# A two-layer transformer kernel: both mixtures of experts handed on by chunks

## What was changed

The last pair of the first mixture leaves its loop. In it each chunk's sums are copied and transposed as soon as its last product is in, into banks of their own. The sums of squares for the RMS norm are taken by ScalarE's Square with an accumulator, from PSUM; GpSimd takes the power; VectorE multiplies from PSUM, adds, takes the statistics and normalizes (before, ScalarE normalized). Transposes to features are put between the input matmuls of block 0. At the other end of the blocks, output, norm, features and logits are done by chunks inside the last block and behind it, expert 0's weights are made by matmuls and copies as in the first mixture, and the sums are opened ahead. Transposes at the kernel's end use four banks. Three matmuls into a bank that nobody reads are put before the first mixture's weights.

```diff
 
+        def norm_pow(g, S_, k, c):
+
+            g.wait_ge(S_["stat"], upto(k, c))
+            g.tensor_tensor(rs[:, ts_(c)], vh[:, ts_(c)], mhalf[:, ts_(c)], ALU.pow).then_inc(S_["rstd"], 1)
+
+        def v_norm_apply(v, S_, src, k, c):
+
+            v.wait_ge(S_["rstd"], upto(k, c))
+            for t in tiles(c):
+                last = v.tensor_scalar(XN[:, t, :], src[:, t, :], ag[:, t, 0:1], rs[:, t:t + 1], ALU.subtract, ALU.mult)
+            last.then_inc(S_["normed"], 1)
...
+            for _ in range(3):
+                pe.matmul(PS[:, 7, :], ident[:, :], HT[:, cs(0)], start=True, stop=True)
...
+            with pe.Fori(0, E0 // 2 - 1):
+                pe_pair0(pe, {})
+            pe_pair0(pe, {IT + 5: 0, IT + 7: 1, 2 * IT + 1: 2, 2 * IT + 2: 3})
+
+        def pe_pair0(pe, out_at):
...
+                if i in out_at:
+                    pe_back0(pe, out_at[i])
...
+        BACK0 = (0, 1, 2, 6)
+
+        def pe_back0(pe, c):
+            pe.wait_ge(s_oc, c + 1)
+            for j, t in enumerate(tiles(c)):
+                last = pe.transpose(PS[:, BACK0[c], P * j:P * j + P], OT[:, P * t:P * t + P], ident[:, :])
+            last.then_inc(s_ott, 1)
...
+            for i in range(2 * IT):
+                act_gelu0(a, i)
+                if i == IT + 4:
+                    act_sum0(a, 0)
+                if i == IT + 6:
+                    act_sum0(a, 1)
+            act_sq0(a, 0)
+            act_sum0(a, 2)
+            act_sq0(a, 1)
+            act_sum0(a, 3)
+            act_sq0(a, 2)
+            act_sq0(a, 3)
...
+        def act_sum0(a, c):
+
+            a.wait_ge(s_hfree, 4 + IT + M0 * (c + 1))
+            a.activation(OT[:, cs(c)], PS[:, c, :], ACT.Copy).then_inc(s_oc, 1)
+
+        def act_sq0(a, c):
+
+            a.wait_ge(s_ott, c + 1)
+            for j, t in enumerate(tiles(c)):
+                last = a.activation(OT[:, P * t:P * t + P], PS[:, BACK0[c], P * j:P * j + P], ACT.Square, accum_out=vh[:, t:t + 1])
+            last.then_inc(s_sq3, 1)
...
+        def v_moe0_out(v, chain):
+
+            def x2(c):
+                v.wait_ge(s_rs3, c + 1)
+                for j, t in enumerate(tiles(c)):
+                    last = v.scalar_tensor_tensor(out=XN[:, t, :], in0=PS[:, BACK0[c], P * j:P * j + P], scalar=rs[:, t:t + 1], in1=n2g[:, :],
+                                                  op0=ALU.mult, op1=ALU.mult)
+                chain.link(last)
+                chain.link(v.tensor_tensor(X[:, ts_(c), :], X[:, ts_(c), :], XN[:, ts_(c), :], ALU.add))
+                norm_stats(v, chain, S4, X, c, 1e-5, False)
+
+            v.sem_inc(SM["stat"], NC)
+            v.sem_inc(SM["normed"], NC)
+            x2(0)
+            for c in range(1, NC):
+                x2(c)
+                v_norm_apply(v, S4, X, 4, c - 1)
+            v_norm_apply(v, S4, X, 4, NC - 1)
...
+        def pe_back(pe, OT):
             for c in range(NC):
-                pe.wait_ge(s_oc, NC * n + c + 1)
-                if n or c:
-                    pe.wait_ge(s_y, NC * n + c)
+                pe.wait_ge(s_oc, NC + c + 1)
                 for j, t in enumerate(tiles(c)):
-                    last = pe.transpose(PS[:, 7, P * j:P * j + P], OT[:, P * t:P * t + P], ident[:, :])
+                    last = pe.transpose(PS[:, 4 + c, P * j:P * j + P], OT[:, P * t:P * t + P], ident[:, :])
...
                 else:
+                    if b == NB - 1:
+                        pe_out1(pe, 0)
                     pe_f2(pe, b, m, range(KF // 2))
                     pe_u2(pe, n + m - 1)
                     pe_f2(pe, b, m, range(KF // 2, KF))
                     if b < NB - 1:
                         pe_k(pe, b + 1, 0)
+                    else:
+                        pe_out1(pe, 1)
                 pe_t2(pe, n + m)
             if b < NB - 1:
                 pe_inputs(pe, b + 1)
             else:
+                pe_turn1(pe, 0)
+                pe_out1(pe, 2)
+                pe_logits1(pe, 0)
+                pe_turn1(pe, 1)
                 pe_u2(pe, n + NC - 1)
+                pe_logits1(pe, 1)
+                pe_out1(pe, 3)
+                pe_turn1(pe, 2)
+                pe_logits1(pe, 2)
+                pe_turn1(pe, 3)
+                pe_logits1(pe, 3)
+
+        def pe_out1(pe, c):
+
+            pe.wait_ge(s_bx2, NC * (NB - 1) + c + 1)
+            if c == 3:
+                pe.wait_ge(s_x3, 1)
+            for j in range(TPC):
+                x = pe.transpose(PS[:, c % 3, P * j:P * j + P], HT[:, CH * c + P * j:CH * c + P * j + P], ident[:, :])
+            x.then_inc(s_bxt, 1)
+
+        def pe_turn1(pe, c):
+            pe.wait_ge(SM["normed"], upto(5, c))
+            if c >= 2:
+                pe.wait_ge(SM["feat"], upto(5, c - 2))
+            for j, t in enumerate(tiles(c)):
+                x = pe.transpose(PS[:, 3 + c % 2, P * j:P * j + P], XN[:, t, :], ident[:, :])
+            x.then_inc(SM["turned"], 1)
+
+        def pe_logits1(pe, c):
+            pe.wait_ge(R1["s_in"], 16 + 16 * E1)
+            pe.wait_ge(SM["feat"], upto(5, c))
+            for t in tiles(c):
+                x = pe.matmul(PS[:, 5, E1 * t:E1 * t + E1], HT[:, P * t:P * t + P], gate1[:, :], start=True, stop=True)
+            if c == NC - 1:
+                x.then_inc(R1["s_mm"], 1)
...
+            if b == 0:
+                norm_turn(pe, S4, 4, 1, (S4["feat"], 1))
             pe_q(pe, b, 1)
             pe_k(pe, b, 1)
...
         def pe_blocks(pe):
             pe.wait_ge(s_lw[0], LW)
+            norm_turn(pe, S4, 4, 0)
             pe_q(pe, 0, 0)
             pe_k(pe, 0, 0)
...
             if b == 0:
+                act_feat4(a, 0)
                 act_qr(a, b, 0)
...
                 if b < NB - 1:
                     act_inputs(a, chain, b + 1)
                 else:
+                    act_feat1(a, 0)
+                    act_feat1(a, 1)
                     act_x2(a, b, NC - 1)
+                    act_feat1(a, 2)
+                    act_feat1(a, 3)
+
+        def act_feat1(a, c):
+            a.wait_ge(SM["turned"], upto(5, c))
+            a.activation(HT[:, cs(c)], PS[:, 3 + c % 2, :], ACT.Identity, scale=modc[:, 1, 4:5], bias=modc[:, 1, 3:4]).then_inc(SM["feat"], 1)
...
+                if b == NB - 1 and m == NC - 1:
+                    v_out1(v, chain, 0)
+                    v_stat1(v, chain, 0)
+                    v_out1(v, chain, 1)
+                    v_norm_apply(v, SM, X, 5, 0)
...
                 else:
+                    v_stat1(v, chain, 1)
                     v_stats(v, chain, 1, 6, s_t2, s_ep2, NC * NB - 1)
+                    v_norm_apply(v, SM, X, 5, 1)
                     v_apply(v, 1, 6, N2, s_r2, s_u2, s_n2, NC * NB - 1)
+                    v_out1(v, chain, 2)
+                    v_stat1(v, chain, 2)
+                    v_out1(v, chain, 3)
+                    v_stat1(v, chain, 3)
+                    v_norm_apply(v, SM, X, 5, 2)
+                    v_norm_apply(v, SM, X, 5, 3)
+
+        def v_out1(v, chain, c):
+            v.wait_ge(s_bxt, c + 1)
+            chain.link(v.tensor_tensor(X[:, ts_(c), :], X[:, ts_(c), :], PS[:, c % 3, :].rearrange("p (t d) -> p t d", t=TPC), ALU.add))
+            v.sem_inc(s_x3, 1)
+
+        def v_stat1(v, chain, c):
...
+                if b == NB - 1:
+                    norm_pow(g, SM, 5, 0)
+                    norm_pow(g, SM, 5, 1)
                 g2(n + NC - 1)
+            norm_pow(g, SM, 5, 2)
+            norm_pow(g, SM, 5, 3)
         d0.close()
...
         def sp_moe1(sp):
-            for e in range(E1):
-                sp.dma_start(R1["gate"][:, e:e + 1], A["L1_ffn_gate_w"][e].rearrange("(p a) -> p a", a=1)).then_inc(R1["s_in"], 16)
             for k in range(2):
                 sp_expert1(sp, k, k)
             sp_weights(sp, R1)
-            for k in range(2):
-                sp_row1(sp, k, k)
...
-            pe.wait_ge(R1["s_pd"], 2)
+        def pe_sums1(pe):
+
             pe.wait_ge(s_zero, 1)
             for c in range(NC):
                 pe.matmul(PS[:, c, :], ident[:, :], zero[:, :], start=True, stop=False, skip_group_check=True)
             pe.sem_inc(s_xsfree, 2)
+
+        def pe_moe1(pe):
+
+
+            pe.wait_ge(s_sb0[0], 4 * NC)
...
             for c in range(NC):
-                norm_rstd(g, chain, SM, 3, c, True)
-            for c in range(NC):
-                norm_rstd(g, chain, S4, 4, c, False)
+                g.wait_ge(s_sq3, c + 1)
+                if c == 0:
+                    g.sem_inc(SM["rstd"], NC)
+                a = ts_(c)
+                chain.link(g.tensor_scalar(vh[:, a], vh[:, a], 1.0 / D, 1e-6, ALU.mult, ALU.add))
+                g.tensor_tensor(rs[:, a], vh[:, a], mhalf[:, a], ALU.pow).then_inc(s_rs3, 1)
+                if c:
+                    norm_pow(g, S4, 4, c - 1)
+            norm_pow(g, S4, 4, NC - 1)
...
+                act_row(a, R0, SB, c)
             act_moe0(a)
-            act_back(a, 0, OT, s_hfree, 1.0)
-            for c in range(NC):
```

(223 more changed lines are left out.)

## The program it belongs to

```python
def _moe(x, gate_w, w1, w2):                       # first layer: 8 experts, top 2, with a capacity
    ...
    h = jax.nn.gelu(jnp.einsum('ecd,edf->ecf', padded_x, w1), approximate=False)
    out_padded = jnp.einsum('ecf,efd->ecd', h, w2).reshape(N_EXPERTS * capacity, D)
    ...
def _rmsnorm(x, w):
    var = jnp.mean(x * x, axis=-1, keepdims=True)
    return w * (x * jax.lax.rsqrt(var + EPS_NORM))
# x = x + gate * _rmsnorm(ffn + moe(ffn), norm2_w); the second layer begins with _layernorm(x) * (1 + scale) + shift
def _block(x, p):                                  # eight of these, linear attention and a feed-forward net
    ...
    return (x, None)
# x = x + gate * blocks(...); then _layernorm(x) * (1 + scale) + shift goes to the second mixture
scores = jax.nn.softmax((x2d @ gate_w.T).astype(jnp.float32), axis=1)
top_scores, sel = jax.lax.top_k(scores, top_k)
for e in range(w1.shape[0]):                       # second mixture: 8 experts, hidden 352
    xe = jnp.where((eid == e)[:, None], xr, 0.0)
    h = jax.nn.silu(xe @ w1[e]) * (xe @ w3[e])
    out = out + h @ w2[e]
# x = x + gate * (that sum), the output
```

## Baseline

| what | us |
|---|---|
| time, median of 3 (2030.09 to 2036.85) | 2030.13 |
| the profiled execution's own time | 2029.81 |
| its span | 2028.1 |
| PE, DVE, ACT, POOL busy | 1723.4, 1358.1, 1159.0, 290.5 |
| one pair of experts of the first mixture, start to start of the weight row's wait in the chain | 1110.9 to 1139.9 |
| first junction, 1165.0 to 1202.5: PE, DVE, ACT, POOL busy | 7.75, 20.16, 17.10, 12.39 |
| granted PE clock there, and in the pairs before it | 0.54, 1.00 |
| 1700 to 1760, the second junction: PE, DVE, ACT, POOL busy | 29.84, 20.33, 17.22, 8.14 |
| granted PE clock there | 0.66 |
| last block's last second feed-forward product ends | 1707.6 |
| first copy after the second mixture's last sum starts | 2018.13 |

### One profiled run, no edit

How to read it: one execution, slowest core, us unless ns; L and a number is a source line. 1 busy time by engine, 2 the same in 40 slices (tenths; PEclk the granted TensorE clock), 3 DMA queues, 4 the chain that set the end, 5 groups by cost and what they waited for, 6 DMA issues and landing times.

```text
span 2028.1 us, 28151 instructions
## 1 busy us (share of the span) xinstructions
PE 1723.4 (85%) x10382; PEld 768.5 (38%) x10382; DVE 1358.1 (67%) x2666; ACT 1159.0 (57%) x2106; POOL 290.5 (14%) x384
## 2 busy tenths in 40 slices
PE   5798058799999999999969948888988887499998
PEld 3798055122222222222344424444444443244443
DVE  6998876999999999999343355656656565122222
ACT  5565003298999999999823355666656664222222
POOL 4465002300000000000000021111111112011110
PEclk8999578599999999999979969999999999599999
DMA  1000000112000000000114200000000000211340
GB/s 50 1 2 1 0 0 9 48 31 38 2 2 2 2 2 1 2 2 2 33 33 88 68 0 1 16 16 16 16 1 16 16 0 1 59 36 46 49 58 25
DMA packets 74590, 40.15 MB, mean 20 GB/s; under 512 B 22128, under 2 KB 70768, under 8 KB 74464
## 3 DMA queue, kind: packets, MB, share of 16 engines
q1 hardware_dynamic: 73888, 37.70, 9.2%
q10 hardware_dynamic: 576, 0.79, 0.1%
HBM read 35.13 MB, written 3.15 MB: 19 GB/s over the span
## 4 chain that ended last, share of the span: by engine, by line
PE 55%; DVE 30%; ACT 7%; issue 4%; DMA 3%; SPq 1%; POOL 1%; DVEq 0%; ACTq 0%; POOLq 0%
DVE MX L1130 17%; PE PS L1642 6%; PE PS L1648 5%; PE PS L1212 5%; PE PS L2074 4%; PE PS L2075 4%; PE PS L2084 4%; PE PS L1238 3%; PE PS L1593 3%; DMA SB<-scr_w 3%; PE PS L525 2%; PE PS L1612 2%; PE PS L1089 2%; DVE MS L629 2%; PE PS L1484 2%
## 5 line engine op out<-in xcount | busy, mean ns | idle before, releaser
L1271 ACT ACTIVATE tmpb<-PS 128x512 f32<-128x512 f32 x1024 | 554.2, 595 | 75.6 <-PE PS L1238 56.5
L1130 DVE TENSOR_REDUCE MX<-PS 128x2 f32<-128x1024 f32 x512 | 584.4, 1215 | 17.6 <-PE PS L1089 15.5
L1212 PE MATMUL PS<-tmpb,VS 128*32 128x256 f32 x4096 | 327.7, 392 | 1.5 <-ACT tmpb L1271 0.6
L1089 PE MATMUL PS<-KST,QST 56*128 56x512 bf16 x1024 | 205.6, 400 | 18.5 <-DVE MX L1130 16.7
L1238 PE MATMUL PS<-QST,KST 59*128 59x512 bf16 x1024 | 200.5, 388 | 3.6 <-DMA QST<-NMP 0.6
L2109 DVE TENSOR_TENSOR HG<-HG,PS 128x512 f32<-128x512 f32 (+1 forms) x96 | 65.9, 686 | 199.5 <-PE PS L2075 199.5
L2099 ACT ACTIVATE HG<-PS 128x512 f32<-128x512 f32 (+1 forms) x96 | 57.2, 596 | 208.0 <-PE PS L2074 208.0
L1212 PEld LDWEIGHTS PS<-tmpb,VS 128*32 128x32 f32 x4096 | 80.8, 108 | 196.0 <-issue 108.0
L1238 PEld LDWEIGHTS PS<-QST,KST 59*128 59x128 bf16 x1024 | 49.4, 92 | 222.2 <-ACT tmpb L1271 208.8
L1642 PE MATMUL PS<-X,WF 128*128 128x512 f32 x256 | 128.3, 636 | 4.2 <-ACT X L1787 4.2
L1803 ACT ACTIVATE HF<-PS,CL 128x512 f32<-128x512 f32 x128 | 88.0, 687 | 68.5 <-PE PS L1642 68.5
(11 more groups left out here) (326 smaller groups left out, 2549.1 us busy)
## 6 DMA issues: line engine op xcount, KB each, us to landing
SB<-scr_w SPq DMA_DIRECT2D x15, 1024.0 KB, 14.9
WF<-in_L_attn_Wf SPq DMA_DIRECT2D x16, 256.0 KB, 3.0
QST<-NMP SPq DMA_DIRECT2D x192, 1.0 KB
G<-in_L_ffn_w SPq DMA_DIRECT2D x16, 176.0 KB, 2.4
W<-in_L_ffn_w SPq DMA_DIRECT2D x16, 128.0 KB, 2.1
QST<-scr_q SPq DMA_DIRECT2D x14, 128.0 KB
scr_q<-tmpb SPq DMA_DIRECT2D x3, 512.0 KB, 3.6
KST<-scr_k SPq DMA_DIRECT2D x14, 96.0 KB
```

The lines of the kernel that those rows point to most:

```text
L1089: pe.matmul(PS[:, b + x, :], QST[r, 2 * g + jj, CH * qc + P * t:CH * qc + P * t + P], KST[r, g, cs(kc)], start=True, stop=True).then_inc(s ...
L1130: r = v.tensor_reduce(MX[:, :, m // (TPC * NC), m // NC % TPC, m % NC], PS[:, b:b + 2, :], AX.X, ALU.max)
L1212: last = pe.matmul(PS[32 * j:32 * j + 32, 3, h], VS[:, kt, u // NC, :], PB[:, kt % 2, j, h], start=(kt == 0 and half == 0), stop=(kt == NT ...
L1271: a.activation(PB[:, kt % 2, j, :], PS[:, at % 3, :], ACT.Exp, scale=HD ** -0.5).then_inc(s_exp, 1)
```

## Expected

TensorE was taken to wait at the junctions on serial chains of ScalarE, GpSimd and VectorE and on one DMA. Savings of 22 + 24 + 3 - 4 = 45 us gave 1985 us, range 1973 to 1998.

## On the chip

New time over old: 0.9745, so faster.

The changed kernel takes 1980.26 us (1979.27 to 1981.85, 4 runs); the kernel before, timed with it, 2030.89 us. The ratio is 0.9745, 95% interval 0.9725 to 0.9765: 2.5% faster.

| stretch, to its end | before, us | after, us | difference |
|---|---|---|---|
| the last copy of attention values (code that the change does not touch; 1016.5 to 1019.4 in the runs below) | 1017.1 | 1019.0 | +1.9 |
| first expert product of the first mixture | 33.0 | 29.6 | -3.4 |
| last sum of its experts | 114.7 | 117.4 | +2.7 |
| first output matmul of block 0 (first junction) | 55.5 | 31.7 | -23.8 |
| last second feed-forward product of block 7 | 487.3 | 489.6 | +2.3 |

What follows compares the result with a forecast made beforehand.

Steps and rivals of the forecast that it cites:

- First hand-over, predicted at 33 us: From the experts' last sum to block 0's first output matmul: 33 us instead of 55.
- the 22 predicted: Saving claimed between the experts' last sum and block 0's first output matmul: 22 us.
- VectorE, not ScalarE's squares, sets this: Between the experts' end and block 0: VectorE's work, about 19 us for four chunks, sets the 33 us.
- 4 + 19 - 2: VectorE's end after the experts: squares and power 4 us, four chunks 19, copies starting 2 before the pair's end.
- 2 + 11: Behind VectorE's norm: transposes and features 2 us, the rest of block 0's inputs about 11 us.
- Second hand-over, predicted gain 24 us: Last block's second feed-forward product to weight row in SBUF, 60 us before: chunk order and matmuls for DMA save 24.
- The end, predicted gain 3 us: Kernel's end: with four banks the last transposes and adds overlap; about 3 of 7.5 us go.
- The -4 in the sum: Loss of 4 us from the three unread matmuls and a low clock in block 0's inputs together.
- The second half: Block 0's inputs: TensorE at its lower clock, part of the 4 us loss.

## Afterwards

### Why the prediction was right

1985 us was predicted, with a range of 1973 to 1998, and 1980.3 was measured. The kernel became 2.5% faster because two serial hand-overs, in which TensorE mostly waited, were taken apart into chunks and moved partly under the work before them: the one from the first mixture to block 0 shrank from 55.5 to 31.7 us, the one from the last block to the second mixture, which also lost a DMA through DRAM, from 61.4 to 35.8 us. With the first hand-over alone put back the kernel took 2000.6 us and that hand-over 55.4 us.

**First hand-over, predicted at 33 us: right; measured 31.7.** The step that explains most is where VectorE begins. Before, its first multiplication with the norm's weights came 19.5 us after the experts' last sum, behind four rounds through one PSUM bank (7.8 us), statistics of all chunks (7.4), and the power and ScalarE's normalization (4.3). Now ScalarE takes the sums of squares from PSUM, and VectorE begins 1.2 us before the last sum. With nothing copied inside the last pair it began 4.0 us after the sum, the hand-over took 38.7 us and the kernel 1984.6 us: work inside the pair is worth 7.0 us of the 24, 5.3 of them net. The larger part came with the separate banks, the squares on ScalarE and the order by chunks; no run takes banks and squares apart. The saving is not free: the expert stage in front is 2.7 us longer, so that the net from the first expert product to block 0's first output matmul is 170.2 to 149.1 us, 21 us against the 22 predicted. About 1.3 of the 2.7 us lie in the last pair, where transposes and waits for ScalarE's copies now stand between the products (from its last wait for a weight row to the last sum 12.7 us, before 11.3). The other 1.4 lie ahead of it, in three DMAs of weight rows that took 13.2 to 13.3 us and before 12.6 to 12.9, in code that is the same.

**"VectorE, not ScalarE's squares, sets this": wrong in its first half.** VectorE's part ended 16.4 us after the last sum, but the output matmul came 15.3 us later still. When all chunks were added and normalized first, and only then turned into block 0's inputs, VectorE ended at the same place (16.1 us after the sum), and the hand-over grew from 31.7 to 38.7 us, the kernel to 1986.1 us. So what bounds the hand-over behind its first chunk is also the queue of features, input matmuls and exponentials on TensorE and ScalarE, and running those beside VectorE is worth 7 us. That the sum came out right is in part luck, because two terms were off in opposite ways. VectorE was to end 21 us after the last sum (4 + 19 - 2) and did after 16.4: the first copy began 9 us before the last sum and not 2, and its part took 17.5 us and not 19. Features and the remaining inputs were to take 13 us behind it (2 + 11) and took 15.3. The terms as they were written make 34 us, not 33.

**Second hand-over, predicted gain 24 us: right; measured 25.6.** The prediction split it into 14 us from the order by chunks and 10 from replacing a DMA by matmuls. The traces show 13.7 and 11.9. With that DMA put back alone it took 17.6 us from the copy of the transposed weights to GpSimd's first product, against 5.2, and the kernel took 1996.6 us. The 13.7 us are read from the traces; no run puts the order back alone at this hand-over.

**The end, predicted gain 3 us: right; measured 3.2.** Four banks let VectorE's adds follow one another, as the trace shows; no run tests them alone.

**The -4 in the sum: wrong in sign for its first half, not seen for its second.** It was the author's estimate of what the three matmuls that nobody reads and a low clock in block 0's inputs would lose together; no run shows these 4 us. The three matmuls fit into the time in which VectorE computes the weights, and the sixteen row matmuls behind them ran at a granted clock of 1.00 in 3.85 us; before the change at 0.55 in 6.70 us. The stretch up to the first expert product became 3.4 us shorter. With the three matmuls alone left out the row matmuls took 5.48 us and the stretch was 1.6 us longer, so that 1.6 of the 3.4 us are shown to be theirs. Of the others 1.2 are the difference between 6.70 and 5.48 us, both without fillers, and 0.5 lie in eight matmuls ahead of them whose code is the same (1.62 us before, 1.13 after, 1.61 in one of the other changed kernels).

The second half was TensorE at its lower clock in block 0's inputs. There it was, but it had been there before the change as well: the first four of these matmuls took 3.61 us, at a granted clock of 0.50 up to 1177.8 us, and before the change the clock was 0.53 over the first 3.2 us of the inputs. Block 0, from its first output matmul to block 1's, went from 63.8 to 64.8 us, but took 63.4 to 63.8 in the four other kernels with the new hand-over, so that this 1.0 us is not shown to be the change's. All blocks together went up by 2.3 us: 1.0 in block 0, 0.4 in the last, which now has other work in it, and 0.9 in six blocks whose code is the same. This mis-sized term, -4 where the stretch with the fillers gave +3.4, is the main reason that the forecast was 5 us too long; the 2.3 us in the blocks and 1.9 us in code ahead of the change went the other way.

### What to carry to other kernels

At a hand-over between stages look for the first operation behind it of the engine with most to do there, and ask what it comes behind: here its first step for the first chunk came 19.5 us after the last sum, behind copies, transposes and statistics of chunks that it did not need yet, and moving its start by 20.7 us gave most of the 24 us. Then check that the next stage's inputs run beside it; without that, 7 of 24 us were lost again. Weights that take a way through DRAM to reach all partitions can cost less as a few matmuls and copies (here 5.2 against 17.6 us, where TensorE was idle anyhow).

### What the runs showed of the hardware

Matmuls whose result nobody reads, put into a wait, made later ones faster: the same sixteen took 3.85 us at a granted clock of 1.00 behind them, and 6.70 and 5.48 us at 0.55 and 0.69 in the two kernels without them. They did not raise the clock: it was 1.00 in all three kernels when TensorE's wait began, and it fell in the two without them. In the kernel before, TensorE was busy for 0.67 us from 1037.1 to 1041.8 us, and the clock was 0.50 from 1041.8 to 1048.5. In the kernel without the fillers it was busy for 0.34 of 3.3 us, and the clock fell 0.7 us behind the start of the row matmuls:

```profile
1040.90:1044.20 3.30, 0.34 (x2) 0.15 (x2) 2.40 (x9) 0.00 (x0) 0.00 (x0) 1.00 0.00 0
...
1044.80:1048.20 3.40, 3.40 (x18) 3.40 (x18) 0.69 (x1) 0.60 (x1) 0.00 (x0) 0.51 0.21 55
```

With the fillers TensorE was busy for 3.27 of the 4.5 us ahead of the row matmuls, and the clock stayed at 1.00. The work up to the row matmuls is the same in the two kernels without fillers, and yet 28 of their 32 records ran at the lower clock in one and 18 in the other; no run shows why.

At the second hand-over the gain in clock did not last. The row matmuls there ran at 1.00, TensorE then waited 2.33 us for GpSimd's product, and the expert matmuls began at 1.00; 0.9 us later the clock fell to 0.50. Over the first 4.6 us it was 0.63, no better than before the change, where TensorE had waited 12.25 us in front of them and they began at 0.50. Windows of the kernel after, and of the kernel before:

```profile
1716.90:1720.70 3.80, 3.80 (x32) 3.63 (x32) 0.69 (x1) 1.35 (x3) 0.00 (x0) 1.00 0.18 47
1723.00:1727.60 4.60, 4.54 (x7) 2.01 (x8) 0.69 (x1) 0.60 (x1) 1.26 (x1) 0.63 0.83 75
```

```profile
1723.00:1724.00 1.00, 0.94 (x3) 0.49 (x3) 0.00 (x0) 0.00 (x0) 0.96 (x1) 0.99 0.77 57
1724.00:1727.30 3.30, 3.30 (x5) 1.33 (x4) 0.69 (x1) 0.60 (x1) 0.30 (x1) 0.50 0.86 80
```

```profile
1769.00:1773.20 4.20, 4.19 (x7) 1.86 (x7) 0.58 (x1) 0.60 (x1) 1.26 (x1) 0.63 0.34 73
```

A wait of 2.33 us was so followed by 3.3 us of matmuls at the lower clock, one of 12.25 us by 3.0 us; why the clock was low in either case no run here shows.

ScalarE's square with an accumulator over 128x128 from PSUM was cheap: four of them took 1.13 us (1162.16 to 1163.29 us in the timeline of the kernel after), less than the 1.66 us that ScalarE took for four normalizations of that size before the change, from SBUF.
